# Layer 2 to layer 3 of a four-layer graph network: another order of work at the layer boundary

### Which function is being tuned?

```python
# layer 2 (its values h come from a gated input, a product and a layer norm)
attention = softmax(where(adj > 0, leaky_relu(s1[:, None] + s2[None, :], 0.2), NEG))
x = x + elu(attention @ h + h)
# layer 3
h  = maximum(layernorm(x), 0.0)
Wh = h @ W
s1, s2 = Wh @ a1, Wh @ a2
attention = softmax(where(adj > 0, leaky_relu(s1[:, None] + s2[None, :], 0.2), NEG))
x = x + attention @ Wh
```

### What was edited?

The items between layer 2's last steps and layer 3's step 0 are put in another order. SC, SV, SB and V of half 0 leave the last steps of layer 2 and come behind its last AV and OUT. The first two G no longer stand before ELU; all four G of half 0 with key half 0 follow T of half 1. Of the G of half 1 with key half 0, one stands before SB of half 1, two behind CB and one in step 0 (four stood before C). WARM 12 and 3 around T become 8 and 2, and the WARM 8 before CB goes.

```diff
         else:
-            put(*g[0][0][0:2], ("ELU", 1), ("LN", 3, 1), ("WARM", 12), ("NR", 3, 1), ("T", 3, 1), ("WARM", 3))
-            put(*g[0][0][2:], *g[1][0][0:2], ("SC", 3, 1), ("SV", 3, 1), ("SB", 3, 1), ("V", 3, 1), ("SA", 3, 0))
-            put(("WARM", 8), *g[1][0][2:], *g[0][1], ("C", 3, 0), ("CB", 3, 0))
+            put(("SC", 3, 0), ("SV", 3, 0), ("SB", 3, 0), ("ELU", 1), ("LN", 3, 1), ("V", 3, 0), ("WARM", 8))
+            put(("NR", 3, 1), ("T", 3, 1), ("WARM", 2), *g[0][0], ("SC", 3, 1), ("SV", 3, 1), g[1][0][0])
+            put(("SB", 3, 1), *g[0][1], ("V", 3, 1), ("SA", 3, 0), ("C", 3, 0), ("CB", 3, 0), *g[1][0][1:3])
...
-        beside[0] += [("SA", layer, 1)]
+        beside[0] += [("SA", layer, 1)] + ([("G", 3, 1, 3, 0)] if layer == 3 else [])
...
-            beside[steps] += [("SC", 3, 0), ("SV", 3, 0)]
-            beside[steps + 1] += [("SB", 3, 0), ("V", 3, 0)]
```

### What did one profiled run look like?

How to read it: one execution, slowest core, us unless ns; L and a number is a source line. 1 busy time by engine, 2 the same in 40 slices (tenths; PEclk the granted TensorE clock), 3 DMA queues, 4 the chain that set the end, 5 groups by cost and what they waited for, 6 DMA issues and landing times.

```text
span 250.5 us, 4966 instructions; the slowest of 8 cores (245.9 to 250.5 us)
## 1 busy us (share of the span) xinstructions
PE 202.5 (81%) x1725; PEld 140.9 (56%) x1747; DVE 182.1 (73%) x515; ACT 103.5 (41%) x153; POOL 126.3 (50%) x117
## 2 busy tenths in 40 slices
PE   6865998998897999999966669975797794969683
PEld 6533576664332455556645356643786782849572
DVE  2798683858477687878596664688989329869892
ACT  2372565331035555655443621203546422225640
POOL 5650112371505999989378540444947602048350
PEclk9999899999799999999999977999599779597999
DMA  4995000001211110000000000000000000000011
GB/s 136 317 318 135 0 3 0 3 0 39 54 38 48 45 37 3 3 0 4 3 0 3 0 0 3 0 4 0 0 0 3 0 1 1 3 0 0 0 44 42
DMA packets 8472, 8.07 MB, mean 32 GB/s; under 512 B 2048, under 2 KB 7424, under 8 KB 8448
## 3 DMA queue, kind: packets, MB, share of 16 engines
q1 hardware_dynamic: 8448, 7.75, 10.6%
HBM read 5.65 MB, written 0.52 MB: 25 GB/s over the span
## 4 chain that ended last, share of the span: by engine, by line
PE 46%; DVE 19%; issue 16%; POOL 13%; ACT 3%; POOLq 1%; DVEq 0%
POOL adj_sb L1305 10%; PE bank L540 5%; PE bank L582 4%; PE bank L733 4%; DVE junk L1061 4%; PE bank L581 3%; PE bank L501 3%; PE bank L511 3%; PE bank L619 3%; DVE hn L927 2%; PE bank L728 2%; PE bank L722 2%; PE bank L565 2%; PE bank L631 2%; PE bank L566 1%
## 5 line engine op out<-in xcount | busy, mean ns | idle before, releaser
L1268 POOL TENSOR_TENSOR p_lo<-p 128x1024 f16<-128x1024 f32 (+1 forms) x35 | 61.0, 1760 | 37.7 <-ACT p L820 37.5
L820 ACT ACTIVATE p<-bank 128x1024 f32<-128x1024 f32 (+1 forms) x48 | 42.3, 882 | 40.1 <-PE bank L582 25.8
L722 PE MATMUL bank<-v,adj_sb 128*128 128x129 f32 x256 | 38.7, 311 | 10.3 <-ACT adj_sb L838 9.1
L1305 POOL TENSOR_TENSOR adj_sb<-adj_sb,mask_t 128x512 f32<-128x512 f32 x27 | 31.0, 1172 | 23.9 <-DVE adj_sb L1154 23.7
L722 PEld LDWEIGHTS bank<-v,adj_sb 128*128 128x128 f32 x256 | 35.6, 220 | 13.0 <-issue 7.6
L1061 DVE CUSTOM_DVE_ANT_0 junk<-bank,mask_a 128x512 bf16<-128x512 f32 x40 | 26.5, 687 | 15.3 <-PE bank L540 13.1
L838 ACT ACTIVATE adj_sb<-adj_sb,s_slope 128x512 f32<-128x512 f32 x32 | 22.8, 720 | 23.3 <-POOL adj_sb L1305 21.8
L1061 DVE CUSTOM_DVE_ANT_0 junk<-bank,mask_a,mx_half 128x512 bf16<-128x512 f32 x40 | 28.5, 747 | 4.5 <-PE bank L540 3.1
L1154 DVE SCALAR_TENSOR_TENSOR adj_sb<-adj_sb,s_rise,bank 128x512 f32<-128x512 f32 x32 | 22.7, 741 | 4.7 <-ACT adj_sb L856 4.6
L582 PE MATMUL bank<-st_q,st_k 97*128 97x512 f16 x64 | 24.3, 380 | 1.7 <-ACT st_q L831 0.9
L733 PE MATMUL bank<-mask_t,ident_b 128*128 128x512 bf16 x86 | 23.8, 416 | 0.5 <-issue 0.4
(11 more groups left out here) (148 smaller groups left out, 380.4 us busy)
## 6 DMA issues: line engine op xcount, KB each, us to landing
adj_sb<-in_adj SPq DMA_DIRECT2D x8, 512.0 KB, 9.9
x_sb<-in_x SPq DMA_DIRECT2D x2, 256.0 KB, 3.8
st_k<-high SPq DMA_DIRECT2D x16, 32.0 KB, 1.9
st_q<-high SPq DMA_DIRECT2D x16, 32.0 KB, 1.8
out<-x_sb SPq DMA_DIRECT2D x2, 256.0 KB, 2.3
w_v<-in_v SPq DMA_DIRECT2D x4, 64.0 KB, 6.7
st_k<-low SPq DMA_DIRECT2D x8, 32.0 KB, 1.8
st_q<-low SPq DMA_DIRECT2D x8, 32.0 KB, 1.9
```

Of the source, the lines that this page charges most:

```text
L722: last = pe.matmul(bank[:, bk, col:col + VW], p_gat[:, s % 4, tile_cols(n)], values[:, kt], start=first, stop=(kt == T - 1), skip_group_ch ...
L820: act.activation(p32[:, at, 0:width], flat, ACT.Exp, scale=scale).then_inc(exp_done, 1)
L1268: pool.tensor_tensor(p_lo[:, at, cols], p32[:, at, cols], p_hi[:, at, cols], ALU.subtract)\
L1305: pool.tensor_tensor(zm[:, s % 4], z[:, s % 4], mask_t[:, kt, cols_of(hf)], ALU.add).then_inc(zm_pool, 1)
```

### How long did it take before?

| what | value |
|---|---|
| time, median of 3 runs | 252.65 us (252.41 to 254.81) |
| profiled execution: its own time, span of the slowest core | 252.65 us, 250.5 us |
| span of the eight cores | 245.9 to 250.5 us |
| busy over the span: TensorE, VectorE, ScalarE, GpSimd | 81%, 73%, 41%, 50% |
| granted TensorE clock, 195 to 205, 205 to 213, 213 to 223, 223 to 243 us | 0.67, 0.92, 0.72, 0.91 of full speed |
| VectorE busy, 213 to 223 and 223 to 243 us | 6.92 of 10 us, 19.01 of 20 us |
| one G (line 1127), 204 to 224 us | 685 ns, one starting every 0.61 us |
| one mask on GpSimd (line 1305), 204 to 224 us | 1157 ns |

### What happened to the run time?

The changed kernel takes 246.97 us (median of 4 runs, 245.59 to 248.65); the kernel before, run beside it, 253.73 us. The profiled execution took 245.59 us; its slowest core is core 3 with a span of 243.5 us (before: core 4, 250.5 us).

What follows compares the result with a forecast made beforehand. From about 198 to 222 us one serial chain was taken to bound the kernel, held up by work ahead in TensorE's queue. First Z 3.5 to 5.4 us sooner, less 0.6 us, nets likeliest 3.9: 248.8 us, range 247.0 to 250.8.

Steps and rivals of the forecast that it cites:

- The last AV follow at once: End of layer 2: the last two AV follow at once, about 1.3 us each, so OUT starts 4.4 us sooner.
- V and WARM hold the transpose up: Between OUT and transpose: SB, V (2.0 us) and WARM 8 (1.8 to 3.4 us) come first; 1.8 to 3.4 us remain.
- Behind the transpose: Transpose to layer 3's first Z: one G less before the shifts, no WARM before CB; 1.5 us more gained.
- The sum: Layer 3's first Z was to come 3.5 to 5.4 us sooner; net gain 2.9 to 4.8 us, likeliest 3.9.
- The maximum in step 0 costs 0.6 us: Layer 3, step 0: VectorE is nearly full (19 of 20 us), so the G put there costs 0.6 us.
- The fear that fewer WARM products let the clock fall through layer 3 and eat the gain: First gap through layer 3: near half clock, V, WARM, AV take twice as long; about 253.5 us; over 1% slower: 0.04.

### Why was the prediction wrong?

The main cause of the gain is the move: score columns, broadcast and values of half 0 (SC, SV, SB, V) no longer stand in TensorE's queue ahead of layer 2's last two AV, so from the end of the last exponential to OUT it is 1.25 us on every core in place of 6.39 us, and the moved work stands where TensorE had waited for 3.2 us right before the transpose (a wait of 1.8 us is left ahead of SB). With the move alone the kernel took 247.33 us, ratio 0.968, against 0.971 for the whole change; with all of the change but the move 252.78 us, ratio 0.992. On the middle core the move alone gave 7.4 us (249.3 to 241.9 us), the rest alone 2.7 us and both together 8.5 us. The direction and this cause were forecast; the size was not: 3.9 us were forecast, the measured 2.9% of 252.65 us are about 7.3 us, and the 246.97 us lie 0.03 us under the lower bound.

- **The last AV follow at once; forecast 4.4 us, measured 5.14 us.** From the end of the last exponential to OUT's first reciprocal it was 6.39 us on seven cores and is 1.25 us on all eight. The forecast let the last two AV run one behind the other from the start of the last exponential, 1.3 us each, about their length where the granted clock was 0.73; the first of them now starts 0.34 us ahead of the last exponential, and both take 2.27 us together. A part of the gain is clock: on the one core of the kernel before that ran this stretch at a granted clock of 1.00, the old order took 4.76 us.
- **V and WARM hold the transpose up; forecast: of the 4.4 us only 1.8 to 3.4 us remain. This step failed.** The forecast had the rows ready 5.7 us after OUT's start, as they are, but the transpose 6.8 to 8.4 us after it, behind V at 2.0 us, its length at half clock, and eight WARM products at 1.8 to 3.4 us, up to theirs. On five of eight cores V takes 1.11 us, V and the products run at a granted clock of 1.00, and the transpose starts 5.45 us after OUT (5.75 us before): there 5.14 + 0.30 = 5.4 us remain. At full clock the work fits into the 3.2 us in which TensorE had waited for the rows; without the eight products the transpose would start only 0.21 us sooner, as a kernel without them showed. On the other three cores it starts 7.0 to 8.2 us after OUT, as forecast; on the slowest one V takes 2.02 us and the products 3.62 us. Why just these three run at half clock there is open.
- **Behind the transpose; forecast 1.5 us less, measured 2.6 to 4.2 us less. This term was mis-sized.** From transpose to the first Z it was 10.5 us on the core that was read, up to 12.0 us on others, and is 7.7 to 7.9 us. The forecast counted one maximum less and the dropped WARM products; for these it was about right: with all of the change but the move, where TensorE still has no work for 3.6 us before the transpose, the stretch is 8.9 to 9.0 us, 1.6 us less on the core that was read. It put the clock at nothing, and that is the other 1.1 us: SC takes 1.02 in place of 1.71 us, V 1.11 in place of 2.02 us, and the granted clock there, 0.57 to 0.68 over the eight cores before, is 0.97 to 1.00. Whether the wait right before the transpose sets this clock was tried both ways. With the wait filled in the old order by 14 more products with an unused result, the clock behind it was 1.00 on four cores and 0.82 on four, the time from the transpose to VectorE's first operation on the score columns fell from 3.8 to 3.9 us to 2.80 us on every core, and the middle core was 1.8 us shorter. With the eight products ahead of the transpose left out of the new order, so that TensorE waits 1.35 us there, the clock was 0.50 to 0.53 and that step 3.75 us. The time of the old order with the filled wait didn't change clear of noise (ratio 0.996, 0.989 to 1.004), so this share is shown in stages and on the middle core, not in the metric.
- **The sum.** The forecast's terms, 1.8 to 3.4 us and 1.5 us, make 3.3 to 4.9 us; it wrote 3.5 to 5.4 us for the first Z. That slip of up to 0.5 us is small beside the two terms above.
- **The maximum in step 0 costs 0.6 us: right.** From the first Z to the end it was 28.62 us on the slowest core before and is 29.29 us.
- **The fear that fewer WARM products let the clock fall through layer 3 and eat the gain: not borne out.** In the 20 us behind the first Z the granted clock is 0.83 to 1.00 over the cores against 0.91 to 1.00 before, and the time from the first Z to the end grew by 0.7 us, about the maximum put there. Over the whole span the clock rose, from 0.940 and 0.932 on the two dies to 0.956 and 0.960.
- **One core was read for eight.** The slowest core before took 22.6 us from exponential to first Z, three others 24.1 to 24.2 us; it was the slowest because it came late to the boundary, at 199.26 us against 196.65 us for core 3. Of the 7.0 us between the two slowest spans, 4.6 us are the boundary and step 0 (22.62 - 17.34 - 0.67), and 2.4 us are the earlier arrival (199.26 - 196.87), in code that the change doesn't touch. So between these two cores the boundary gained what was forecast (2.9 to 4.8 us), because the slowest core of the changed kernel is one that is held up. The mean over the eight cores is the better measure: exponential to first Z fell from 23.1 to 15.3 us, 7.2 us net of step 0, and the middle core gained 7.5 us.

The Trainium skill says in "TensorE: Matmul & The Clock Gate", section "What's actually happening", that the array's clock has two levels, 1.2 and 2.4 GHz, that the lower is the default and that activity releases it. The rows here agree on the levels: the same eight products of V take 2.02 us at a granted clock of 0.50 and 1.11 us at 1.00, and the lower one stands behind the wait before the transpose. That activity releases it shows only late here: behind that wait TensorE was busy 11.53 of 12.0 us while the granted clock averaged 0.57.

What stays open: the worth in whole time of the changed WARM counts. With those of before in the new order, the kernel took 249.45 us (246.56 to 250.28), while the middle core was at 241.3 us against 240.8 us.

### What carries over to other kernels?

Look in an in-order queue for work of the next stage that stands ahead of the last products of this one, and for a hole (a wait without work) behind them: moving the first into the second paid twice here, once for the chain and once for TensorE's clock behind the hole. Before work is charged to the critical path, see whether the engine was waiting there, and take its length at the clock that it will run at. Read all the cores at the stage that changes, not only the slowest: that one may be slow for a reason elsewhere.

### What was not expected of the hardware?

- The half clock outlasted the hole. In the kernel before, TensorE was busy 11.53 of the 12.0 us behind a hole of 3.2 us, and the granted clock was still 0.57 over these 12 us. Without the eight WARM products ahead of the transpose, 8.70 busy us of 9.4 ran at 0.50.
- Two cores with the same program differ in which stretches run at half clock: in the same execution of the changed kernel, V between OUT and the transpose took 1.11 us on core 0 and 2.02 us on core 3, and the boundary 14.5 and 17.3 us. Both cores had the same wait of 1.8 us shortly before it (behind SC), so not every wait is followed by half clock.
